# A decoder layer on eight cores: constants loaded behind the first weights, matmul operands padded to 128 rows, more warm-up matmuls

## The chip, the cores and the metric

One Trainium2 chip, all of its 8 cores, each with its own launch of the same program on one of the 8 sequences; the cores don't talk to each other. The metric is the device time in microseconds (us) of the slowest core. Cores 0 to 3 lie on one die, cores 4 to 7 on the other.

## What is computed

A pre-norm decoder layer in fp32, per core a sequence of 128 tokens with 512 features: a Mamba block, cross-attention with 32 query and 8 key/value heads, and a gated low-rank expert layer. The start of it is what the change touches:

```python
def _L0_attn_ref(hidden_states, W_in, conv_w, conv_b, W_x, W_dt, b_dt, A_log, D, W_out):
    proj = hidden_states @ W_in.T
    x, gate = (proj[..., :D_IN], proj[..., D_IN:])            # D_IN = 1024
    xpad = jnp.pad(x, ((0, 0), (K - 1, 0), (0, 0)))           # K = 4
    xc = conv_b
    for j in range(K):
        xc = xc + conv_w[:, j] * xpad[:, j:j + L, :]
    x = jax.nn.silu(xc)
    ssm = x @ W_x.T
    ts, Bm, Cm = (ssm[..., :R], ssm[..., R:R + N], ssm[..., R + N:])   # R = 32, N = 16
    ts, Bm, Cm = rms_forward(ts), rms_forward(Bm), rms_forward(Cm)
    dt = jax.nn.softplus(ts @ W_dt.T + b_dt)
    A = -jnp.exp(A_log.astype(jnp.float32))
    def step(state, inp):
        dt_t, B_t, C_t, u_t = inp
        dA = jnp.exp(dt_t[..., None] * A)
        state = state * dA + (dt_t * u_t)[..., None] * B_t[:, None, :]
        return (state, jnp.einsum('bdn,bn->bd', state, C_t))
    ...
x = x + _L0_attn_ref(_layernorm(x), ...)
x = x + _L0_xattn_ref(_layernorm(x), ctx_4096, ctx_4096, ...)
x = x + _L0_ffn_ref(_layernorm(x), ...)
```

## The kernel before, in words

Five engines run lists of instructions written out by hand, joined by semaphores; each engine keeps its order, so a wait holds up all that is behind it. All loads are issued by SyncE (SP) into one DMA queue, in the order of the program. The 1024 channels of the Mamba block are 8 chunks `c` of 128 partitions.

Loads (L263 to L272): `xres` (the input, two halves), `cst_sb` (88 KB: A_log, the taps, bias and D; 704 bytes a partition), four loads of 512 KB with the weights of the first projection (`w_x_in`, two chunks each, semaphores `win_in`), `wx_sb`, `wdt_sb` (65 rows: 32 of dt weights, 32 unused, the bias in row 64), four loads of 512 KB with the gate weights, `ctx_sb` and a quarter of the key weights. Then SP waits for `ssm_ok` and sends the normalized B and C rows to DRAM (L275 `bc_rows`), issues a further 512 KB of key weights (L276), waits until the rows have landed, and issues five loads that spread four of them each over 128 partitions (L280, `bbc`, `cbc`).

TensorE: 7 warm-up matmuls (L1069), the transposes of the normalized input (`turn_rows(0)`, L1037), then the first projection chunk by chunk (`in_x`, L1063: 4 matmuls a chunk, shown as 8 since a fp32 matmul is two instructions), then `ssm_part(c)` (L1100) as the `u` of each chunk is there, with the gate projection of chunk 0 (`in_gate`, L1091) between chunks 4 and 5, the mean of squares (L1121), two more gate chunks, and after `ssm_ok` the dt matmuls (`dt_part`, L1107, 65 rows) and the spreading matmuls (`spread_rows`, L1137, 64 rows: one column of the identity, broadcast, times the `ssm` rows). After these come gate chunks 3 and 4 to 7.

VectorE: statistics of the input, then at L735 it waits for `cst_sb` and clips A_log, and only then normalizes (`normed`, L717) and copies half of the transposed input (L722); L741 negates `na`; then 24 convolution taps (L751), three a chunk. ScalarE: 1/std (L472, L474), exp of A_log (L485), its half of the transposed copy (L479), the table load for silu (L487, 1.28 us), and then for each chunk the first tap (L492, needs the projection and `cst_sb`) and silu (L497).

After `ssm_ok`: ScalarE and VectorE make dt by softplus (L518 to L524, L783 to L804); GpSimd multiplies dt*u by B (L388 for chunk 0, quarter by quarter, the second of them after the load of `bbc`; L402 for the rest, 14 of 8 states each), VectorE scans (L840) and multiplies by C. GpSimd's L402 row of chunk 2 waits for `dtu1_ok` (L899) of VectorE; from there on to 70 us GpSimd's products set the pace, and then TensorE.

Of the kernel before, what the change touches and what calls it, by code (L numbers as in the profile page):

```python
# [19 lines left out]
P = 128  # L20
SEQ, DM = 128, 512
KT = DM // P
DIN = 1024
NC = DIN // P
NS, RDT = 16, 32
SSM = RDT + 2 * NS
TAPS = 4
BIAS_ROW, DT_ROWS = SSM, SSM + 1
# [17 lines left out]
GATE_COPIES = (0, 2, 4, NC)  # L46
WARM_UPS = 7
WQ_SLOTS, WD_SLOTS, WD_HI_SLOTS = 4, 4, 3
# [14 lines left out]
def bass_decoder(nc, x, cst, w_x_in, w_gate, w_x, w_dt, ctx_t, w_k, w_v, w_out, w_q, w_d, w_a, w_b, w_r, keys, out):  # L63
    ctx = ExitStack()
    with ctx:
        def sb(name, shape, scope=ctx, dtype=F32):
            return scope.enter_context(nc.sbuf_tensor(name, shape, dtype))

        def sem(name):
            return ctx.enter_context(nc.semaphore(name))  # L70
# [14 lines left out]
        wx_sb = sb("wx_sb", [P, NC, SSM])  # L85
        wdt_sb = sb("wdt_sb", [DT_ROWS, DIN])
        win = w_big[:, :].rearrange("p (a c k d) -> p a c k d", a=2, c=NC, k=KT)
# [39 lines left out]
        with ExitStack() as sc:  # L127
# [9 lines left out]
            rms_r = sb("rms_r", [SSM, SEQ], sc)  # L137
            ssm = sb("ssm", [DT_ROWS, SEQ], sc)
            bbc = sb("bbc", [P, NS, SEQ], sc)
# [9 lines left out]
        with ExitStack() as sc:  # L149
# [35 lines left out]

        zero_ok, const_ok, ones_ok, al_ok, ea_ok, na_ok = (sem(n) for n in (
            "zero_ok", "const_ok", "ones_ok", "al_ok", "ea_ok", "na_ok"))

# [72 lines left out]
        def _(eng):  # L261
            for h, cols in enumerate(halves):
                eng.dma_start(xres[:, cols], x[:, cols]).then_inc(x_in[h], 16)  # L263
            eng.dma_start(cst_sb[:, :, :], cst).then_inc(cst_in, 16)
            for k in range(WIN_DMAS):
                eng.dma_start(win[:, 0, WIN_PER * k:WIN_PER * (k + 1)], w_x_in[k]).then_inc(win_in[k], 16)
            eng.dma_start(wx_sb[:, :, :], w_x).then_inc(wx_in, 16)
            eng.dma_start(wdt_sb[:, :], w_dt).then_inc(wdt_in, 16)
            for k in range(WIN_DMAS):
# [196 lines left out]
        def _(eng):  # L466
# [15 lines left out]
            eng.wait_ge(const_ok, 5)  # L482
            rstd_of(0)
            eng.wait_ge(al_ok, 1)
            act(na[:, :, :], na[:, :, :], ACT.Exp).then_inc(ea_ok, 1)  # L485
            xt_copy(0)
            nc.scalar.preload_act_table_set("silu_and_others")  # L487
# [217 lines left out]
        def _(eng):  # L705
# [18 lines left out]


            nc.vector.memset(ssm[BIAS_ROW:BIAS_ROW + 1, :], 1.0).then_inc(ones_ok, 1)

            for h, cols in enumerate(halves):
# [3 lines left out]
            nc.vector.bn_aggr(mv[:, :], x_stats[:, :, :]).then_inc(ln_stat, 1)  # L732

            eng.wait_ge(cst_in, 16)
            nc.vector.tensor_scalar(na[:, :, :], cst_sb[:, :, 0:NS], A_LOG_MAX, None,  # L735
                                    ALU.min).then_inc(al_ok, 1)
            eng.wait_ge(ln_rstd, 1)
            normed()
            xt_copy(0)
            eng.wait_ge(ea_ok, 1)  # L740
# [290 lines left out]
        def _(eng):  # L1031
# [36 lines left out]
            for _ in range(WARM_UPS):  # L1068
                mm(bank[7][:, 0:SEQ], ident[:, :], mask[:, :], start=True, stop=True)  # L1069
            turn_rows(0)  # L1070

            def in_x(c):
# [53 lines left out]
            eng.wait_ge(conv_ok, NC)  # L1126
            eng.wait_ge(ones_ok, 1)
            eng.wait_ge(ssm_ok, 1)
            def spread_rows(i):

                is_c, j = SPREAD[i]
                if i == 2:

                    eng.wait_ge(graw_ok, 1)
                for n in range(PART):
                    row = RDT + NS * is_c + PART * j + n
                    ins = mm(rows_bank[i][:, SEQ * n:SEQ * (n + 1)], ident[0:SSM, row:row + 1].broadcast_to([SSM, P]),  # L1137
                             ssm[0:SSM, :], start=True, stop=True)
                ins.then_inc(rows_full, 1)
# [307 lines left out]
```

## Time and profile before

| | |
|---|---|
| median of 3 runs | 184.65 us (184.6 to 184.74) |
| the profiled execution's own time | 184.9 us |
| its span, slowest core (core 2) | 183.1 us |
| spans of cores 0 to 7 | 181.0, 182.1, 183.1, 181.2, 181.5, 182.6, 178.4, 180.8 us |
| TensorE, VectorE, ScalarE, GpSimd busy on core 2 | 164.7, 109.5, 110.9, 116.8 us |
| chain that ended last, by engine | TensorE 65%, GpSimd 13%, DMA 10%, issue 5%, VectorE 3%, ScalarE 2% |

A row of the timeline or of the chain gives its start in us from the core's first instruction, its length, engine and line, the tile written and read, and how many instructions it stands for; in brackets the idle time of the engine ahead of it and what ended that. Times of cores can be set beside each other, since all run the same list. A busy TensorE is not one at its peak: its matmuls last twice as long at the lower of its two clocks (1.2 and 2.4 GHz), so the granted clock is read beside the busy time.

### The profile page before, as it was taken

To read this page: it belongs to the slowest core of one execution; us is meant where nothing else is said; L and a number is where in the kernel's file an instruction comes from. 1 tells how busy PE (TensorE), PEld (TensorE's weight loads), DVE (VectorE), ACT (ScalarE), POOL (GpSimd) and SP (SyncE) were. 2 spreads that over 40 slices of the span, in tenths; PEclk is the share of its full clock that TensorE was granted. 3 is DMA by queue.
4 is the path that set the end of the run, shared out by engine and by line. 5 is a ranking of instruction groups with operands and counts; after the bars stand their busy time and mean duration, and the time that the engine had idled before them with its cause. 6 is when DMAs were issued, how large, how long until landed. Compare 5 with 4: busy or idle time off the path is not lost.

```text
span 183.1 us, 3211 instructions; the slowest of 8 cores (178.4 to 183.1 us)
## 1 busy us (share of the span) xinstructions
PE 164.7 (90%) x1147; PEld 147.0 (80%) x1147; DVE 109.5 (60%) x226; ACT 110.9 (61%) x306; POOL 116.8 (64%) x88
## 2 busy tenths in 40 slices
PE   5399998766899997999999889999999999999993
PEld 5199887765899985777765879999989898978893
DVE  2317639879999999999934034342342414364662
ACT  2515758773778689778704764966758494854230
POOL 5001406095999999998610689598799969649110
PEclk9958999999579999999999999999999999999999
DMA  5899929999999999940002892019496750000001
GB/s 75 207 307 317 346 60 117 148 266 321 313 340 353 319 331 335 356 174 2 0 0 64 263 315 113 0 23 363 156 349 172 319 231 4 0 0 0 4 0 57
DMA packets 6765, 32.59 MB, mean 178 GB/s; under 512 B 893, under 2 KB 1565, under 8 KB 4190
## 3 DMA queue, kind: packets, MB, share of 16 engines
q1 hardware_dynamic: 6750, 32.39, 56.8%
q8 instruction: 9, 0.15, 0.3%
q14 instruction: 6, 0.05, 0.1%
HBM read 32.11 MB, written 0.28 MB: 177 GB/s over the span
## 4 chain that ended last, share of the span: by engine, by line
PE 65%; POOL 13%; DMA 10%; issue 5%; DVE 3%; ACT 2%; SPq 1%; DVEq 0%
PE bank L1063 20%; PE bank L1197 8%; POOL dbu L402 7%; DMA bbc<-bc_rows 5%; PE bank L1055 5%; PE bank L1057 5%; PE bank L1056 5%; PE bank L1242 4%; DMA w_big<-in_w_x_in 4%; PE bank L1174 4%; PE bank L1213 3%; POOL ch L376 3%; PE bank L1251 2%; PE bank L1091 1%; DVE dt L804 1%
## 5 line engine op out<-in xcount | busy, mean ns | idle before, releaser
L423 POOL TENSOR_TENSOR w_big_lo<-w_big,wd_hi 128x2048 fp32r<-128x2048 f32 (+1 forms) x9 | 36.8, 4094 | 15.6 <-ACT wd_hi L636 15.6
L1197 PEld LDWEIGHTS bank<-ch,ident 128*128 128x128 f32 x256 | 31.8, 197 | 9.3 <-DVE ch L855 4.8
L1197 PE MATMUL bank<-ch,ident 128*128 128x128 f32 x256 | 33.6, 283 | 4.7 <-DVE ch L855 3.4
L402 POOL TENSOR_TENSOR dbu<-dtu,bbc 128x1024 f32<-128x1024 f32 x14 | 33.1, 2373 | 2.5 <-issue 2.5
L1063 PEld LDWEIGHTS bank<-xt,wq_sb 128*128 128x128 f32 x256 | 29.7, 192 | 1.1 <-issue 0.6
L1063 PE MATMUL bank<-xt,wq_sb 128*128 128x128 f32 x256 | 30.1, 275 | 0.3 <-ACT xt L479 0.3
L840 DVE TENSOR_TENSOR_SCAN bank<-bank,dbu 128x512 f32<-128x512 f32 x24 | 28.9, 1218 | 1.4 <-POOL dbu L388 0.9
L565 ACT ACTIVATE bank<-dt,na 128x127 f32<-128x127 f32 x80 | 24.7, 356 | 6.3 <-DVE bank L816 5.6
L628 ACT ACTIVATE pr<-sm,nmx 128x128 f32<-128x128 f32 x32 | 12.5, 390 | 16.0 <-DVE nmx L928 16.0
L565 ACT ACTIVATE bank<-bank,na 128x127 f32<-128x127 f32 x48 | 13.3, 346 | 7.3 <-DVE bank L816 7.2
L855 DVE TENSOR_TENSOR ch<-bank,cbc 128x512 f32<-128x512 f32 x24 | 16.4, 689 | 0.0
L938 DVE TENSOR_TENSOR pt_lo<-bank,pt_hi 128x512 fp32r<-128x512 f32 (+1 forms) x9 | 5.7, 631 | 16.2 <-ACT pt_hi L648 16.2
L636 ACT ACTIVATE wd_hi<-w_big 128x2048 fp32r<-128x2048 f32 x8 | 15.2, 1904 | 0.0
L1055 PE MATMUL bank<-wd_hi,at_hi 128*128 128x512 f32 (+1 forms) x36 | 14.3, 397 | 0.0
L1057 PE MATMUL bank<-w_big_lo,at_hi 128*128 128x512 f32 (+1 forms) x36 | 13.3, 370 | 0.0
L1056 PE MATMUL bank<-wd_hi,at_lo 128*128 128x512 f32 (+1 forms) x36 | 13.2, 368 | 0.0
L924 DVE TENSOR_TENSOR sm<-bank,mask 128x512 f32<-128x512 f32 (+1 forms) x9 | 5.7, 632 | 12.5 <-PE bank L1242 12.5
L346 POOL TENSOR_TENSOR ud<-u,cst_sb 128x256 f32<-128x256 f32 x4 | 2.5, 617 | 16.2 <-ACT u L497 16.2
L1063 PE MATMUL bank<-xt,w_big 128*128 128x128 f32 x64 | 10.1, 335 | 2.1 <-DMA w_big<-in_w_x_in 2.1
L448 POOL TENSOR_TENSOR pr<-pr,rcp 128x512 f32<-128x512 f32 (+1 forms) x9 | 8.5, 950 | 5.1 <-DVE rcp L933 5.1
L1063 PEld LDWEIGHTS bank<-xt,w_big 128*128 128x128 f32 x64 | 9.9, 249 | 2.4 <-DMA w_big<-in_w_x_in 2.4
L376 POOL TENSOR_TENSOR ch<-ch,cbc 128x512 f32<-128x512 f32 x8 | 10.5, 1309 | 1.4 <-DVE ch L840 1.4
(158 smaller groups left out, 319.3 us busy)
## 6 DMA issues: line engine op xcount, KB each, us to landing
w_big<-in_w_d SPq DMA_DIRECT2D x8, 1024.0 KB, 12.3
wq_sb<-in_w_q SPq DMA_DIRECT2D x8, 1024.0 KB, 14.5
w_big<-in_w_x_in SPq DMA_DIRECT2D x4, 512.0 KB, 8.6
w_big<-in_w_gate SPq DMA_DIRECT2D x4, 512.0 KB, 13.3
w_kv<-in_w_k SPq DMA_DIRECT2D x4, 512.0 KB, 11.4
wo_sb<-in_w_out SPq DMA_DIRECT2D x1, 2048.0 KB, 18.0
w_kv<-in_w_v SPq DMA_DIRECT2D x1, 2048.0 KB, 26.6
w_kv<-in_w_a SPq DMA_DIRECT2D x1, 1024.0 KB, 6.4
```

The lines of the kernel that those rows point to most:

```text
L376: nc.gpsimd.tensor_tensor(states_of, states_of, cbc[:, PART * j:PART * (j + 1), :].rearrange("p n t -> p (n t)"), ALU.mult).then_inc(chp_f ...
L402: nc.gpsimd.tensor_tensor(dbu[:, i % DBU_SLOTS, :].rearrange("p (n t) -> p n t", n=2 * PART), dtu[:, c, None, :].broadcast_to([P, 2 * PART ...
L423: nc.gpsimd.tensor_tensor(wd_lo[:, s, heads], wd_sb[:, s, heads], wd_hi[:, g % WD_HI_SLOTS, heads].bitcast(F32), ALU.subtract).then_inc(wd ...
L565: last = act(bank[q % 4][:, SEQ * n + 1:SEQ * (n + 1)], source, ACT.Exp, scale=na[:, c, PART * j + n:PART * j + n + 1])
L636: act(wd_hi[:, g % WD_HI_SLOTS], wd_sb[:, g % WD_SLOTS], ACT.Copy).then_inc(wd_hi_ok, 1)
L840: nc.vector.tensor_tensor_scan(to, bank[q % 4], dbu[:, q // 2 % DBU_SLOTS, COLS * (q % 2):COLS * (q % 2 + 1)], 0.0, ALU.mult, ALU.add).the ...
L855: nc.vector.tensor_tensor(ch[:, q % CH_SLOTS, :], bank[q % 4], cbc[:, PART * j:PART * (j + 1), :].rearrange("p n t -> p (n t)"), ALU.mult) ...
L1055: mm(to, w_hi, m_hi, start=first, stop=False)
L1056: mm(to, w_lo, m_hi, start=False, stop=False)
L1057: return mm(to, w_hi, m_lo, start=False, stop=last)
L1063: ins = mm(to, w(k), m(k), start=k == 0, stop=k == KT - 1)
L1197: ins = mm(to, ident[:, :], ch[:, q % CH_SLOTS, SEQ * n:SEQ * (n + 1)], start=False, stop=q % PARTS == PARTS - 1 and n == PART - 1)
```

## The change

- SP issues `cst_sb` behind the first of the four weight loads of the first projection, not ahead of it.
- VectorE's wait for `cst_sb` and the clipping of A_log move behind `normed()` and `xt_copy(0)`; ScalarE's exp of A_log moves behind its `xt_copy(0)`, and so stands between that copy and the table load for silu.
- The warm-ups are 10 and not 7, identity times identity and not identity times the mask (half of which holds -1e30), and 4 more follow the transposes.
- `wdt_sb` and `ssm` get 128 rows; VectorE clears rows 64 to 127 of both first and then sets row 64 of `ssm` to one; the dt load waits for the clearing. The dt and the spreading matmuls take 128 rows.

```diff
--- before.py
+++ after.py
@@ -44,7 +44,7 @@
 UNIT = 2
 UNITS = NC // UNIT
 GATE_COPIES = (0, 2, 4, NC)
-WARM_UPS = 7
+WARM_UPS, MORE_WARM_UPS = 10, 4
 WQ_SLOTS, WD_SLOTS, WD_HI_SLOTS = 4, 4, 3
 DBU_SLOTS, CH_SLOTS = 3, 8
 KEEP_WARM = 6
@@ -83,7 +83,7 @@
         wq_sb = sb("wq_sb", [P, WQ_SLOTS, HPG, KT, DK])
         wo_sb = sb("wo_sb", [P, NC, DM])
         wx_sb = sb("wx_sb", [P, NC, SSM])
-        wdt_sb = sb("wdt_sb", [DT_ROWS, DIN])
+        wdt_sb = sb("wdt_sb", [P, DIN])
         win = w_big[:, :].rearrange("p (a c k d) -> p a c k d", a=2, c=NC, k=KT)
 
         wd_sb = w_big[:, :].rearrange("p (s h m) -> p s h m", s=WD_SLOTS, h=HPG)
@@ -135,7 +135,7 @@
             sq = sb("sq", [SSM, SEQ], sc)
             rms_ln = sb("rms_ln", [SSM, SEQ], sc)
             rms_r = sb("rms_r", [SSM, SEQ], sc)
-            ssm = sb("ssm", [DT_ROWS, SEQ], sc)
+            ssm = sb("ssm", [P, SEQ], sc)
             bbc = sb("bbc", [P, NS, SEQ], sc)
             cbc = sb("cbc", [P, NS, SEQ], sc)
             dbu = sb("dbu", [P, DBU_SLOTS, 2 * COLS], sc)
@@ -183,8 +183,8 @@
         wa_in, wb_in, wr_in, keys_in = (sem(n) for n in ("wa_in", "wb_in", "wr_in", "keys_in"))
         stored = sems("stored", 2)
 
-        zero_ok, const_ok, ones_ok, al_ok, ea_ok, na_ok = (sem(n) for n in (
-            "zero_ok", "const_ok", "ones_ok", "al_ok", "ea_ok", "na_ok"))
+        zero_ok, const_ok, ones_ok, wdt_zero, al_ok, ea_ok, na_ok = (sem(n) for n in (
+            "zero_ok", "const_ok", "ones_ok", "wdt_zero", "al_ok", "ea_ok", "na_ok"))
 
         x_mv, ln_mv, ln_stat, ln_log, ln_rstd, mean_ok, xn_ok = (sem(n) for n in (
             "x_mv", "ln_mv", "ln_stat", "ln_log", "ln_rstd", "mean_ok", "xn_ok"))
@@ -261,11 +261,13 @@
         def _(eng):
             for h, cols in enumerate(halves):
                 eng.dma_start(xres[:, cols], x[:, cols]).then_inc(x_in[h], 16)
-            eng.dma_start(cst_sb[:, :, :], cst).then_inc(cst_in, 16)
             for k in range(WIN_DMAS):
                 eng.dma_start(win[:, 0, WIN_PER * k:WIN_PER * (k + 1)], w_x_in[k]).then_inc(win_in[k], 16)
+                if k == 0:
+                    eng.dma_start(cst_sb[:, :, :], cst).then_inc(cst_in, 16)
             eng.dma_start(wx_sb[:, :, :], w_x).then_inc(wx_in, 16)
-            eng.dma_start(wdt_sb[:, :], w_dt).then_inc(wdt_in, 16)
+            eng.wait_ge(wdt_zero, 1)
+            eng.dma_start(wdt_sb[0:DT_ROWS, :], w_dt).then_inc(wdt_in, 16)
             for k in range(WIN_DMAS):
                 eng.dma_start(win[:, 1, WIN_PER * k:WIN_PER * (k + 1)], w_gate[k]).then_inc(gate_in[k], 16)
             eng.dma_start(ctx_sb[:, :, :], ctx_t).then_inc(ctx_in, 16)
@@ -481,9 +483,9 @@
             nc.scalar.preload_act_table_set("natural_log_exp_and_others")
             eng.wait_ge(const_ok, 5)
             rstd_of(0)
+            xt_copy(0)
             eng.wait_ge(al_ok, 1)
             act(na[:, :, :], na[:, :, :], ACT.Exp).then_inc(ea_ok, 1)
-            xt_copy(0)
             nc.scalar.preload_act_table_set("silu_and_others")
 
             def first_tap(c):
@@ -723,6 +725,9 @@
                                       bank[1][:, 0:2 * SEQ]).then_inc(xt_dve, 1)
 
 
+            nc.vector.memset(ssm[BIAS_ROW:, :], 0.0).then_inc(ones_ok, 1)
+            nc.vector.memset(wdt_sb[BIAS_ROW:, :], 0.0).then_inc(wdt_zero, 1)
+            eng.wait_ge(ones_ok, 1)
             nc.vector.memset(ssm[BIAS_ROW:BIAS_ROW + 1, :], 1.0).then_inc(ones_ok, 1)
 
             for h, cols in enumerate(halves):
@@ -731,12 +736,12 @@
             eng.wait_ge(x_mv, 2)
             nc.vector.bn_aggr(mv[:, :], x_stats[:, :, :]).then_inc(ln_stat, 1)
 
+            eng.wait_ge(ln_rstd, 1)
+            normed()
+            xt_copy(0)
             eng.wait_ge(cst_in, 16)
             nc.vector.tensor_scalar(na[:, :, :], cst_sb[:, :, 0:NS], A_LOG_MAX, None,
                                     ALU.min).then_inc(al_ok, 1)
-            eng.wait_ge(ln_rstd, 1)
-            normed()
-            xt_copy(0)
             eng.wait_ge(ea_ok, 1)
             nc.vector.tensor_scalar(na[:, :, :], na[:, :, :], -1.0, None, ALU.mult).then_inc(na_ok, 1)
 
@@ -1066,8 +1071,10 @@
 
             eng.wait_ge(const_ok, 5)
             for _ in range(WARM_UPS):
-                mm(bank[7][:, 0:SEQ], ident[:, :], mask[:, :], start=True, stop=True)
+                mm(bank[7][:, 0:SEQ], ident[:, :], ident[:, :], start=True, stop=True)
             turn_rows(0)
+            for _ in range(MORE_WARM_UPS):
+                mm(bank[7][:, 0:SEQ], ident[:, :], ident[:, :], start=True, stop=True)
 
             def in_x(c):
                 eng.wait_ge(win_in[c // WIN_PER], 16)
@@ -1124,7 +1131,7 @@
 
             eng.wait_ge(wdt_in, 16)
             eng.wait_ge(conv_ok, NC)
-            eng.wait_ge(ones_ok, 1)
+            eng.wait_ge(ones_ok, 2)
             eng.wait_ge(ssm_ok, 1)
             def spread_rows(i):
 
@@ -1134,8 +1141,8 @@
                     eng.wait_ge(graw_ok, 1)
                 for n in range(PART):
                     row = RDT + NS * is_c + PART * j + n
-                    ins = mm(rows_bank[i][:, SEQ * n:SEQ * (n + 1)], ident[0:SSM, row:row + 1].broadcast_to([SSM, P]),
-                             ssm[0:SSM, :], start=True, stop=True)
+                    ins = mm(rows_bank[i][:, SEQ * n:SEQ * (n + 1)], ident[:, row:row + 1].broadcast_to([P, P]),
+                             ssm[:, :], start=True, stop=True)
                 ins.then_inc(rows_full, 1)
 
             for k in range(UNITS):
```

## Rows read from the trace of the kernel before

**Rows 1.** Cores: span from first to last instruction, mean granted TensorE clock
```profile
core 2: 183.1 us, clock 0.961
core 3: 181.2 us, clock 0.991
...
core 5: 182.6 us, clock 0.998
core 6: 178.4 us, clock 0.981
```

**Rows 2.** Chain that ended last, core 2: start us, us, what held it
```profile
2.19 7.33 DMA w_big<-in_w_x_in
9.56 10.06 PE bank L1063 x64
...
25.06 1.40 DMA bc_rows<-ssm
26.48 9.73 DMA bbc<-bc_rows
...
46.03 2.36 POOL dbu L402
```

**Rows 3.** Timeline, core 2, 0 to 20 us: start us, us, engine, line, what [idle before it]
```profile
1.72 0.42 SPq L264 DMA_DIRECT2D cst_sb<-in_cst  x1
...
1.99 3.21 PE L1069 MATMUL bank<-mask,ident 128*128 128x128 f32 x14 [1.99 <-POOL mask L328]
...
6.05 0.23 DVE L735 TENSOR_SCALAR na<-cst_sb 128x128 f32<-128x128 f32 x1 [1.51 <-DMA cst_sb<-in_cst]
...
6.31 0.31 ACT L485 ACTIVATE na<-na 128x128 f32<-128x128 f32 x1 [1.15 <-DVE na L735]
...
6.66 0.76 PE L1037 MATMUL bank<-ident,xn 128*128 128x128 f32 x4 [1.46 <-DVE xn L717]
...
7.53 1.28 ACT L487 ACT_TABLE_LOAD   x1
...
11.73 0.46 ACT L492 ACTIVATE conv<-bank,cst_sb 128x128 f32<-128x128 f32 x1 [2.92 <-PE bank L1063]
```

**Rows 4.** Stretches of 1 us, core 2: TensorE busy (instructions), granted clock, DMA share, GB/s
```profile
9.00:10.00 1.00, 0.44 (x2) 0.50 1.03 274
...
15.00:16.00 1.00, 1.00 (x11) 0.93 0.98 246
```

**Rows 5.** Timeline, core 6, 0 to 46 us: the fastest core
```profile
7.12 7.41 PE L1063 MATMUL bank<-xt,w_big 128*128 128x128 f32 x64 [0.65 <-DMA w_big<-in_w_x_in]
...
8.38 0.46 ACT L492 ACTIVATE conv<-bank,cst_sb 128x128 f32<-128x128 f32 x1 [0.51 <-PE bank L1063]
...
16.43 1.16 PE L1091 MATMUL bank<-xt,w_big 128*128 128x128 f32 x8 [0.66 <-DMA w_big<-in_w_gate]
...
20.71 0.33 SPq L275 DMA_DIRECT2D bc_rows<-ssm  x1
...
41.42 2.35 POOL L402 TENSOR_TENSOR dbu<-dtu,bbc 128x1024 f32<-128x1024 f32 x1 [2.51 <-issue]
```

**Rows 6.** Timeline, core 3, 22 to 46 us: VectorE beside GpSimd
```profile
22.32 0.33 SPq L275 DMA_DIRECT2D bc_rows<-ssm  x1
...
29.45 0.43 DVE L788 SCALAR_TENSOR_TENSOR wq_sb<-wq_sb 128x256 f32<-128x256 f32 x1
...
31.78 2.55 POOL L388 TENSOR_TENSOR dbu<-dtu,bbc 128x512 f32<-128x512 f32 x2 [2.52 <-DMA bbc<-bc_rows]
...
33.23 1.38 DVE L788 SCALAR_TENSOR_TENSOR wq_sb<-wq_sb 128x256 f32<-128x256 f32 x1
...
44.25 2.36 POOL L402 TENSOR_TENSOR dbu<-dtu,bbc 128x1024 f32<-128x1024 f32 x1 [2.51 <-issue]
```

**Rows 7.** Costliest groups (the page), weight loads of 128 rows: busy, mean ns, idle
```profile
L1063 PEld LDWEIGHTS bank<-xt,wq_sb 128*128 128x128 f32 x256 | 29.7, 192 | 1.1 <-issue 0.6
```

**Rows 8.** Instructions of line 1107, core 2: ns min/median/max
```profile
L1107 PEld LDWEIGHTS bank<-ssm,wdt_sb x16: 186/192/192, 25.2 to 26.8; 65*128 65x128 f32 x16
```

## The prediction

> **What bounds the kernel now.** I read the cores first, then the chain of waits of the slowest core, then timelines of its first 50 us beside those of faster cores. The time is that of the slowest core: core 2 takes 183.1 us and core 6 178.4, in one and the same program [rows 1]. The reader should see where these 4.7 us arise. On every core there is one GpSimd product, the L402 row of chunk 2, that waits for VectorE. It starts at 46.03 us on core 2 [rows 2], 41.42 on core 6 [rows 5] and 44.25 on core 3 [rows 6]; from there to the end it takes 183.1 - 46.03 = 137.07, 178.4 - 41.42 = 136.98 and 181.2 - 44.25 = 136.95 us. So the tail is rigid at 137.0 us, and whatever the change does must show in the start of that product, which I call T. The dt matmuls, the spreading and the projection matter only as far as they move T on the slowest core.
>
> Next step back: B, when the normalized B and C rows leave (L275). B is 25.06 on core 2 [rows 2], 20.71 on core 6 [rows 5], 22.32 on core 3 [rows 6]. T - B is 20.97, 20.71 and 21.93. So this stage is nearly rigid too, and of the 4.6 us between cores 2 and 6, 4.35 lie ahead of B.
>
> Ahead of B: F, the first convolution tap (L492), is 11.73 on core 2 [rows 3] and 8.38 on core 6 [rows 5]. B - F is 13.33 on core 2, and 12.33 on core 6, of which 0.66 is a wait for gate weights at 16.43 [rows 5], so 11.67 where nothing is in the way. The missing 1.66 us are the clock: core 2 ran the first chunks at a granted clock of 0.50 and came back to full speed in the 16th us [rows 4]. Its 64 projection instructions took 10.06 us [rows 2], against 7.41 on core 6 [rows 5]. Core 2 had fallen to the 1.2 GHz level after it had had nothing but the transposes to do between the end of the warm-ups (1.99 + 3.21 = 5.20) and 9.56 [rows 2, 3].
>
> And S, the start of the projection: 9.56 on core 2, ended by the load of the first weights [rows 2], 7.12 on core 6 [rows 5].
>
> **The change part by part.** *Constants behind the first weights.* The load of the weights is issued 0.47 us earlier (at 1.72 and not 2.19 [rows 2, 3]) and has 88 KB less ahead of it. I put its landing at 8.7 on core 2 (0.47 for the issue, 0.3 for 88 KB at 274 GB/s [rows 4]), between 9.56, no gain, and core 6's 7.12 [rows 5]. The constants now come after it. The input, the constants and the first weights are the same bytes as before, and all of them had landed by 9.56 on core 2. So I take 9.5 for the constants. From below: before they landed 6.05 - 1.72 = 4.33 us after issue [rows 3], and now 512 KB lie ahead, 1.9 us at 274 GB/s [rows 4]: 2.19 + 4.3 + 1.9 = 8.4. From above: if the second weight load, which is right behind, shares the queue with them, 1.9 us more, 11.4.
>
> *What waits for the constants.* ScalarE now has exp of A_log between its transposed copy and the silu table load, and the first tap stands behind both. So F is not S plus a projection, but the landing plus VectorE's clip and ScalarE's exp (6.05 to 6.62, 0.57 us [rows 3]) plus the table load of 1.28 [rows 3], with hops 1.9 us in all. Before, this lay under the wait for the weights (the table load began at 7.53 [rows 3], long before F); that cover is now gone. F = 9.5 + 1.9 = 11.4 on core 2, against 11.73: this gain is only 0.3. Core 6 by the same sum: 7.12 + 1.9 = 9.0, later than its 8.38, with room: its T was 4.6 us ahead of core 2's. VectorE's `normed()` no longer waits for the constants; this brings the transposes forward by up to 1 us, hidden under the longer warm-ups.
>
> *Warm-ups.* 7 took 3.21 us (14 instructions, 0.23 each [rows 3]). Ten take 4.6, to 6.6 at the latest; the transposes 0.76 more [rows 3], to 7.4; then 4 more, 8 instructions of 0.12 (7.41 / 64 [rows 5]) to 0.23, to 8.3 or 9.2. S can't be earlier than that: core 6 loses 1 to 2 us at S, core 2 at most 0.9 of what it won. Is it paid? F has to wait for the constants anyway; S plus the 1.26 us from S to F at full speed (core 6, 8.38 - 7.12 [rows 5]) is 10.5 at the worst, under 11.4. Hidden, and 0.9 us of cover. What they buy is the clock: nearly no idle time between 2.0 and S, where the row had 0.9 to 2 us of work in 4.4.
>
> *B.* With the clock at full level and TensorE ahead of VectorE, B = F + 11.67 = 23.1 on core 2 (core 6 had to wait for the gate weights at 16.43; core 2's would be wanted at F + 7.4 = 18.8, so no wait), against 25.06. Gain 2.0: 0.3 from F, 1.66 from the clock.
>
> *128 rows.* 16 dt and 24 spreading instructions. A weight load takes 192 ns with 65 rows [rows 8] and 192 with 128 rows [rows 7], so I price this at 0. From both sides: no trace of before shows the same matmul with either count; bounded by 40 times the 6 ns between the least and the median of these loads [rows 8], 0.24 us for or against. It may also help to keep the clock up in the idle stretch that follows; I count nothing for it.
>
> *Clearing on VectorE* of 64 x 1024 and 64 x 128: 128 elements took 0.23 with its fixed part [rows 3], so at most 1.8 + 0.3 us from 0.9, ready at 3.1, about when the input arrives; SP reaches the dt load only after 5 us, so its new wait is met and nobody behind it waits. Cover gone, it costs the first statistics up to 0.3 us, which the warm-ups hide. The later negation of `na` stays ahead of VectorE's first tap, and still comes 1.3 us before it.
>
> *T and the end.* T = B + 20.97 = 44.1 on core 2. Core 5, the second slowest [rows 1], gains less and ends below. Span 44.1 + 137.0 = 181.1; the profiled execution took 184.9 for a span of 183.1, so 1.8 around it: 182.9. That execution was 0.25 above the median of 184.65; against the median, **182.7 us**.
>
> **Rivals.** (a) *Constants early.* They land at 8.4, F is 10.5 (then S holds it), B 22.2, T 43.2: 181.8. For it: the queue seems hardly loaded that early. About 181 to 182.
>
> (b) *The clock is not won.* The warm-ups are as wide as before, and the change would not do what it says. Then B - F stays 13.33: B = 24.7, T = 45.7, 184.3. Against it: the present 7 already brought core 2 to full speed, for the transposes took 0.76 for 4 [rows 3]; and even a cold start would have a lead of nearly 3 us over VectorE.
>
> (c) *VectorE beside GpSimd.* On core 3 the `bbc` load landed early relative to B (31.78 - 22.32 = 9.5 us, against 26.48 + 9.73 - 25.06 = 11.15 on core 2 [rows 2, 6]). GpSimd's two L388 products then ran over VectorE's L788, which took 1.38 and not 0.43 [rows 6], and T - B became 21.93. If that befalls core 2, T is 23.1 + 21.9 = 45.0, and the time 183.6. The Trainium skill says on the page "SBUF — State Buffer", in "Who interferes with whom", that a VectorE instruction with two SBUF inputs is blocked for its whole length by a GpSimd instruction that reads SBUF and came first. By that rule an earlier load costs time; the trace agrees, 0.95 us a piece on L788.
>
> (d) *The queue decides.* The five spreading loads are slow everywhere (`bbc` took 9.73 us [rows 2]) and all cores now issue them at nearly the same moment. If the one on core 2 lands at 36.2 as before, T stays 46.0 and the time is 184.6: no change.
>
> (e) *Slower: late constants.* If they trail behind the second weight load, F passes 13.4 (B = F + 11.67 = 25.06 is the point from which this decides), a landing after 11.5. With the load at 12.0, T is 46.5 and the time 185.2. Against it: it takes 2.5 us more than the time by which the same bytes had landed.
>
> **How the numbers follow.** The forecast 182.7 (about 182 to 183.5) gets 0.48; (a) 0.15; (b) 0.11; (c) 0.09; (d) 0.09; (e) 0.08. A measurement of this kernel can tell 0.2% from no change, here 0.37 us. Faster by more (below 184.28): the forecast, (a), (c) and most of (b), 0.80. Within: (d) and the rest of (b), 0.12. Slower: (e), 0.08. The range takes in all but (d), (e) and the lower edge of (a): 181.2 to 184.4.
>
> **What would show it.** Right: warm-ups to about 6.5 and projection on core 2 from 8.3 to 9.2 in 7.4 us at clock 1.00; L735 at about 9.5, then exp, table load and first tap in that order with nothing between; B near 23.1; L402 near 44; tail 137.0. Wrong: a first tap held by the projection and not by the table load (a); a clock of 0.50 in the projection (b); L788 over 1.2 us (c); L388 of the second quarter waiting for `bbc` at 36 (d); L735 after 11.5 (e). If the tail is not 137.0, the ground of the whole sum is gone.

## The result, and the profile after

The kernel with the change takes 0.9897 of the time before, 95% interval 0.9853 to 0.9941: the means of the compared runs are 182.82 and 184.72 us, a gain of 1.9 us. On the median of 184.65 that is 182.75; the forecast was 182.7. The profiled execution took 182.23 us for a span of 180.3, so 1.9 us lie around the span.

In some executions of all these kernels, 32 of the 77 with at most 7 warm-ups and 68 of the 81 with 10 or more (2 of 13 before and 4 of 13 after in the first measurement; no run shows why), cores of one die or both ran at a mean granted clock near 0.84 and the time was 194 to 203 us; they are left out of all ratios and spans. So nine of the twelve kernels below have no ratio, only readings of the undisturbed cores, those with a mean clock above 0.93.

The spans, one row for each core, against 183.1 for the slowest before [rows 1]:

```profile
core 2: 178.9 us, clock 0.988
core 3: 179.5 us, clock 0.990
...
core 5: 178.8 us, clock 0.990
core 6: 179.3 us, clock 0.990
core 7: 180.3 us, clock 0.991
```

Core 7 is the slowest now. Its chain of waits (start, length, what held it) answers to [rows 2]:

```profile
3.13 10.17 DMA w_big<-in_w_x_in
13.34 4.10 PE bank L1068 x32
17.44 1.24 PE bank L1107 x10
18.67 1.09 PE bank L1098 x8
...
22.88 2.21 DMA bc_rows<-ssm
25.11 6.72 DMA bbc<-bc_rows
...
43.42 2.35 POOL dbu L404
```

B is 22.88 against 25.06, T 43.42 against 46.03, and the tail 180.3 - 43.42 = 136.88. The first row is new: the chain begins with the third of the four weight loads of the projection, not the first. The same core's timeline answers to [rows 3] and [rows 5]:

```profile
1.23 0.91 DVE L729 MEMSET wdt_sb<- 64x1024 f32 x1 [0.16 <-issue]
...
1.98 3.91 PE L1074 MATMUL bank<-ident 128*128 128x128 f32 x20 [1.98 <-POOL mask L330]
...
5.73 0.60 PE L1042 MATMUL bank<-ident,xn 128*128 128x128 f32 x4
...
6.17 1.06 PE L1077 MATMUL bank<-ident 128*128 128x128 f32 x8
...
8.74 3.84 PE L1068 MATMUL bank<-xt,w_big 128*128 128x128 f32 x32 [1.52 <-DMA w_big<-in_w_x_in]
8.93 0.23 DVE L743 TENSOR_SCALAR na<-cst_sb 128x128 f32<-128x128 f32 x1 [2.13 <-DMA cst_sb<-in_cst]
9.19 0.31 ACT L488 ACTIVATE na<-na 128x128 f32<-128x128 f32 x1 [2.65 <-DVE na L743]
9.51 1.28 ACT L489 ACT_TABLE_LOAD   x1
...
10.81 1.38 ACT L494 ACTIVATE conv<-bank,cst_sb 128x128 f32<-128x128 f32 x3
...
13.34 4.10 PE L1068 MATMUL bank<-xt,w_big 128*128 128x128 f32 x32 [0.76 <-DMA w_big<-in_w_x_in]
```

The reader should see three things. The constants land at 8.93, and exp, table load and first tap follow with nothing between, so F = 10.81 = 8.93 + 1.88. The projection runs at full pace from its first instruction (32 in 3.84 us, 0.12 each; core 2 before needed 10.06 for 64). And it stops for 0.76 us in the middle, for weights. Core 2's stretches of 1 us show the same pace; their columns are the length, the busy time and the instructions of TensorE, of its weight loads, of VectorE, ScalarE and GpSimd, then the granted clock, the DMA share and GB/s. TensorE made 11 instructions from 9 to 10, where before it made 2 in its 0.44 us of work, at a granted clock of 0.50.

```profile
9.00:10.00 1.00, 1.00 (x11) 1.00 (x10) 0.23 (x1) 0.98 (x2) 0.00 (x0) 1.00 1.03 315
15.00:16.00 1.00, 1.00 (x10) 0.88 (x10) 1.00 (x5) 0.66 (x2) 0.14 (x1) 1.00 0.97 221
```

**A coordinate that the prediction lacked.** Call G the start of the gate matmuls of chunk 0 (L1098, before L1091). On all eight cores of both profiled executions, and on every undisturbed core of the twelve below, B - G is 4.27 or 4.28 us: core 6 before has 16.43 and 20.71 [rows 5], core 7 after 18.60 and 22.88. And where the gate weights are there, G is the end of the projection plus 1.16 to 1.17: 9.56 + 10.06 + 1.17 = 20.79 on core 2 before, 17.44 + 1.16 = 18.60 on core 7 after. G is on TensorE; F is not in it.

| profiled execution, median of 8 cores (latest) | S | F | G | B | T |
|---|---|---|---|---|---|
| before | 8.80 | 10.98 (11.73) | 19.11 (20.79) | 23.39 (25.06) | 44.39 (46.03) |
| after | 8.34 | 10.43 (11.71) | 17.51 (18.60) | 21.79 (22.88) | 42.44 (43.42) |

### The profile page after: what moved, and what is told of

It is laid out like the page before. It is cut to its first block, busy times and chain, and to the rows that moved or that the text cites. A ratio compares the mean times of both kernels' runs of the same rounds, so it can differ in the third digit from the quotient of the medians.

```text
span 180.3 us, 3241 instructions; the slowest of 8 cores (177.7 to 180.3 us)
## 1 busy us (share of the span) xinstructions
PE 162.7 (90%) x1161; PEld 145.0 (80%) x1161; DVE 111.2 (62%) x228; ACT 110.8 (61%) x306; POOL 116.9 (65%) x88
## 4 chain that ended last, share of the span: by engine, by line
PE 62%; POOL 14%; DMA 11%; issue 5%; DVE 3%; ACT 2%; SPq 1%; DVEq 0%; POOLq 0%
PE bank L1068 17%; PE bank L1204 8%; POOL dbu L404 7%; DMA w_big<-in_w_x_in 6%; PE bank L1060 5%; PE bank L1062 5%; PE bank L1061 5%; PE bank L1249 4%; PE bank L1181 4%; DMA bbc<-bc_rows 4%; PE bank L1220 3%; POOL ch L378 3%; PE bank L1258 2%; POOL dbu L390 1%; PE bank L1098 1%
## 5 line engine op out<-in xcount | busy, mean ns | idle before, releaser
L1204 PEld LDWEIGHTS bank<-ch,ident 128*128 128x128 f32 x256 | 30.9, 191 | 11.0 <-DVE ch L860 6.4
L1204 PE MATMUL bank<-ch,ident 128*128 128x128 f32 x256 | 33.1, 279 | 5.9 <-DVE ch L860 4.5
L1098 PE MATMUL bank<-xt,w_big 128*128 128x128 f32 x64 | 10.0, 318 | 2.5 <-ACT cbc L579 2.5
L1098 PEld LDWEIGHTS bank<-xt,w_big 128*128 128x128 f32 x64 | 9.2, 227 | 3.2 <-ACT cbc L579 2.7
## 6 DMA issues: line engine op xcount, KB each, us to landing
w_kv<-in_w_v SPq DMA_DIRECT2D x1, 2048.0 KB, 23.1
```

The costliest lines, as they stand in the source:

```text
L1098: ins = mm(g_bank[n][:, SEQ * at:SEQ * (at + 1)], win[:, 1, c, k, :], xt[:, k, :], start=k == 0, stop=k == KT - 1)
L1204: ins = mm(to, ident[:, :], ch[:, q % CH_SLOTS, SEQ * n:SEQ * (n + 1)], start=False, stop=q % PARTS == PARTS - 1 and n == PART - 1)
```

## The experiments

One profiled execution shows how; for how much, each experiment has many executions, with the span of each core. The table gives the mean span of the undisturbed cores over all executions, with the standard error from resampling whole executions. Executions in which all eight cores count and the others differ little in it: 180.94 and 181.08 us before, 179.26 and 179.28 in the first measurement of the kernel after, but 179.81 and 180.29 with 7 warm-ups. This is the mean core, not the slowest, which lies 1.6 us higher (182.64 before, 180.88 after, where all eight count).

| kernel | cores | mean span, us | ratio of times, interval |
|---|---|---|---|
| before, three batches | 264 | 180.99 ± 0.08 | 1 |
| before, constants moved only | 44 | 180.18 ± 0.11 | 0.9958 (0.992 to 0.9996) |
| before, more warm-ups only | 26 | 179.71 ± 0.19 | |
| after, 7 warm-ups and none behind | 86 | 179.93 ± 0.16 | 0.9951 (0.9912 to 0.9991) |
| the same, table load early | 44 | 179.83 ± 0.16 | 0.9994 (0.996 to 1.0028) |
| after, 10 warm-ups and none behind | 32 | 179.32 ± 0.20 | |
| after | 114 | 179.28 ± 0.08 | 0.9897 (0.9853 to 0.9941) |
| after, table load early | 20 | 179.16 ± 0.29 | |
| after, constants first again | 24 | 179.72 ± 0.28 | |
| after, constants one load later | 22 | 179.69 ± 0.22 | |
| after, 65 and 64 rows | 46 | 179.77 ± 0.12 | |
| after, warm-ups on the mask | 50 | 178.88 ± 0.11 | |
| after, key weights behind | 28 | 179.24 ± 0.24 | |

### Which part pays

*Warm-ups taken back to 7.*

```diff
-WARM_UPS, MORE_WARM_UPS = 10, 4
+WARM_UPS, MORE_WARM_UPS = 7, 0
```

> The changed kernel with 7 warm-up matmuls ahead of the transposes and none behind them (operands as changed). S is the start of the projection, F the first tap, B the departure of the B and C rows, T the GpSimd product of chunk 2. Theory (the warm-ups buy the clock): F stays with the landing of the constants, median 10.4 us as in the changed kernel, but some cores run their first chunks at the 1.2 GHz level, B - F goes from a median of 11.3 to 12 to 13, B and the time rise by 0.7 to 1.5 us: ratio to the kernel before 0.994 to 0.998. Rival (F is held by the constants and the lead of TensorE over VectorE hides a slow projection): B - F stays under 11.7 and the ratio at 0.990.

Ratio 0.9951 (0.9912 to 0.9991). By the ratios half of the gain is gone, by the mean spans 0.65 of 1.71 us. Core 7, the slowest (181.6), has the slow start again; first its timeline, then a stretch of 1 us:

```profile
6.02 1.12 PE L1042 MATMUL bank<-ident,xn 128*128 128x128 f32 x4 [0.68 <-DVE xn L719]
...
8.87 9.67 PE L1068 MATMUL bank<-xt,w_big 128*128 128x128 f32 x64 [1.73 <-DMA w_big<-in_w_x_in]
```

```profile
10.00:11.00 1.00, 1.00 (x7) 1.00 (x7) 0.00 (x0) 0.97 (x1) 0.00 (x0) 1.00 0.98 342
```

Four of eight cores make 4 projection instructions in their first us and not 9 to 11 (after: none; before: six). Core 7's projection takes 9.67 us instead of 7.4, and G is 8.87 + 9.67 + 1.17 = 19.71.

*Constants moved, nothing else, in the kernel before.* SP's order and the two orders that go with it on VectorE and ScalarE:

```diff
-            eng.dma_start(cst_sb[:, :, :], cst).then_inc(cst_in, 16)
             for k in range(WIN_DMAS):
                 eng.dma_start(win[:, 0, WIN_PER * k:WIN_PER * (k + 1)], w_x_in[k]).then_inc(win_in[k], 16)
+                if k == 0:
+                    eng.dma_start(cst_sb[:, :, :], cst).then_inc(cst_in, 16)
```

> The kernel before with only the constants moved: issued behind the first weights, with VectorE's clip behind the transposed copy and ScalarE's exp in front of the silu table load. 7 warm-ups on the mask, 65 rows. Theory (the move brings TensorE's work and the first tap forward, each part of the change gives about half, rows and operand nothing): S a median of 7.8 and F 10.3 as with 7 warm-ups in the changed kernel, B 22.2, ratio 0.993 to 0.997, equal to the 0.995 of the changed kernel with 7 warm-ups. Rival (the 128 rows or the identity operand carry part of that): ratio 0.998 or more.

Ratio 0.9958 (0.992 to 0.9996), mean span 0.8 us below before. S is 7.97 in the median against 8.80, which is the 0.8. But the slow start stays on five of eight cores; on the slowest, core 3 (181.8), the timeline has

```profile
8.62 9.97 PE L1064 MATMUL bank<-xt,w_big 128*128 128x128 f32 x64 [0.65 <-DMA w_big<-in_w_x_in]
8.76 0.23 DVE L739 TENSOR_SCALAR na<-cst_sb 128x128 f32<-128x128 f32 x1 [0.34 <-DMA cst_sb<-in_cst]
```

This kernel and the one with 7 warm-ups differ by the padding, the clearing and the operand of the warm-ups: 180.18 ± 0.11 against 179.93 ± 0.16, ratios 0.9958 and 0.9951. No gain of these can be told from none.

*More warm-ups, nothing else, in the kernel before.*

```diff
-WARM_UPS = 7
+WARM_UPS, MORE_WARM_UPS = 10, 4
...
-                mm(bank[7][:, 0:SEQ], ident[:, :], mask[:, :], start=True, stop=True)
+                mm(bank[7][:, 0:SEQ], ident[:, :], ident[:, :], start=True, stop=True)
             turn_rows(0)
+            for _ in range(MORE_WARM_UPS):
+                mm(bank[7][:, 0:SEQ], ident[:, :], ident[:, :], start=True, stop=True)
```

> The kernel before with the 10 and 4 warm-ups of the changed one on the identity, and nothing else changed. Theory (the clock is most of the gain): S as before, a median of 8.8, every core at the full clock in its first chunks, F = S + 1.3 = 10.1 in place of 11.0, B - F 11.7 to 12.3: B 22.0 and the ratio 0.989 to 0.993. Rival (the warm-ups need the earlier weights to matter): B 23 or later, ratio 0.997 to 1.0.

All eight cores start at full pace, F is S + 1.15 to 1.26 (8.39 and 9.56 in the median), and the mean span is 1.3 us below before. With the constants' 0.8 that would make 2.1; both together give 1.7. Core 5 is the slowest undisturbed one (182.8), and it shows what full pace does not help against. Its timeline:

```profile
8.40 3.75 PE L1063 MATMUL bank<-xt,w_big 128*128 128x128 f32 x32
...
14.13 5.47 PE L1063 MATMUL bank<-xt,w_big 128*128 128x128 f32 x32 [1.98 <-DMA w_big<-in_w_x_in]
```

It waited 1.98 us for the third load, and then its second half took 5.47 and not 3.8. Core 3 waited longer, 2.65 us, and its second half kept full pace, at a granted clock of 1.00:

```profile
13.91 3.84 PE L1063 MATMUL bank<-xt,w_big 128*128 128x128 f32 x32 [2.65 <-DMA w_big<-in_w_x_in]
```

*The other way round: constants first again, in the kernel after,* with their two orders.

```diff
+            eng.dma_start(cst_sb[:, :, :], cst).then_inc(cst_in, 16)
             for k in range(WIN_DMAS):
                 eng.dma_start(win[:, 0, WIN_PER * k:WIN_PER * (k + 1)], w_x_in[k]).then_inc(win_in[k], 16)
-                if k == 0:
-                    eng.dma_start(cst_sb[:, :, :], cst).then_inc(cst_in, 16)
```

> The changed kernel with the constants back ahead of the first weights, and VectorE's clip and ScalarE's exp back ahead of the transposes. Theory (the move gives nearly nothing, since what the earlier weights win is spent on the table load behind the constants): S back to a median of 8.8, F = S + 1.3 = 10.1 as the clock is full, no later than the 10.4 of the changed kernel; B within 0.4 us of its 21.8, ratio 0.988 to 0.992. Rival (the move is the gain): F at 11 or more, ratio 0.996 or higher.

S 8.72 in the median; F 9.98, as S + 1.25, where the kernel after has 10.43. So F came earlier, and the mean span is 179.72 ± 0.28, not below 179.28. The late core was core 4 (182.8): first weights at 10.80 after 2.99 us of waiting, 10 instructions from 11 to 12, then 6 to 7 a us at a granted clock of 0.50 up to 15. In this place the move of the constants is worth 0.4 ± 0.3 us, which is barely told from nothing. So the warm-ups pay in both places (1.3 and 0.65 us), the constants clearly in one only (0.8).

*Ten warm-ups, none behind the transposes.*

```diff
-WARM_UPS, MORE_WARM_UPS = 10, 4
+WARM_UPS, MORE_WARM_UPS = 10, 0
```

> The changed kernel with the 10 warm-ups ahead of the transposes and none behind them. Theory (what counts is that TensorE is at the full clock when the projection starts): the transposes run at full clock on nearly all cores, as with 14; since TensorE then idles for 1 to 2 us up to the projection, a core whose weights land after 9 us may fall back; S is up to 1 us earlier on cores with early weights, with no effect on F. B within 0.3 us of the changed kernel, ratio 0.989 to 0.992. Rival (the 4 behind the transposes are what keeps the clock): half of the cores start at 4 instructions in the first us and not 9 to 11, ratio 0.994 to 0.997.

All cores are at full pace at S (7 to 9 instructions in the first us, where a slow start has 4), mean span 179.32 ± 0.20: the 4 behind bring nothing that shows. Without them S comes earlier, 7.61 in the median against 8.34, and that doesn't show in the span either. The three ahead of the transposes do the work.

### What the first tap decides

If B follows from F, as the prediction had it, then taking exp and its wait out from ahead of the table load must move B.

```diff
             xt_copy(0)
-            eng.wait_ge(al_ok, 1)
-            act(na[:, :, :], na[:, :, :], ACT.Exp).then_inc(ea_ok, 1)
             nc.scalar.preload_act_table_set("silu_and_others")
...
             nc.scalar.preload_act_table_set("natural_log_exp_and_others")
+            eng.wait_ge(al_ok, 1)
+            act(na[:, :, :], na[:, :, :], ACT.Exp).then_inc(ea_ok, 1)
```

(VectorE's negation of `na` moves behind the convolution with it.)

> The changed kernel with ScalarE's exp of A_log and VectorE's negation moved behind the convolution, so that the silu table is loaded before the constants land; the first tap then waits for the constants and the projection alone. S, F, B, T as in the other runs. Theory (exp and table load stand on the path, 1.9 us behind the landing): F comes to the later of landing + 0.1 and S + 1.3, a median of 9.7 and not 10.4, and VectorE's first tap with it; B falls by 0.3 to 0.7 us only, as the landing of the second to fourth weights and of the first gate weights (17.5) is next; ratio to the kernel before 0.985 to 0.989. Rival (the table load is hidden by TensorE's own time anyway): B and ratio as in the changed kernel, 0.990.

F is 9.33 in the median, S + 1.15 to 1.26 on seven cores, 1.1 us earlier than after. B is not: 21.10 to 21.97 on three undisturbed cores and 24.82 on the fourth, core 2. That one had waited until 10.33 for its first weights, and then, for all of its 14 warm-ups, made 6 to 7 instructions a us at a granted clock of 0.50 from 11 to 14. Mean span 179.16 ± 0.29 against 179.28. The same edit with 7 warm-ups has a ratio:

```diff
-WARM_UPS, MORE_WARM_UPS = 10, 4
+WARM_UPS, MORE_WARM_UPS = 7, 0
...
-            eng.wait_ge(al_ok, 1)
-            act(na[:, :, :], na[:, :, :], ACT.Exp).then_inc(ea_ok, 1)
             nc.scalar.preload_act_table_set("silu_and_others")
```

> The changed kernel with 7 warm-ups and the exp of A_log behind the convolution, so that the silu table is loaded before the constants land. Theory (on cores at the full clock the table load holds F, on the others the projection does): F comes to the later of landing + 0.1 and S + 1.3 (full clock) or S + 2.2 (half clock), a median of 9.3 and not 10.3, but B gains less than 0.4 us, as half-speed projections and the landing of later weights hold it: ratio 0.992 to 0.995 beside 0.995 with 7 warm-ups. Rival (F is what decides): B falls by the whole 1 us, ratio 0.989 or less.

Ratio 0.9994 (0.996 to 1.0028). Against the 7 warm-ups alone, F's median is 9.15 and not 10.33; G's is 17.89 and 17.90, B's 22.17 and 22.17. F moved by 1.2 us and B by nothing. (The loads came otherwise too, S at 7.45 and not 7.78, so the medians alone prove little; with B - G at 4.28 on every core they do.) The slowest core, core 1 (182.5), had S at 6.49, the earliest but one of its eight, and shows why that didn't help:

```profile
6.49 4.21 PE L1068 MATMUL bank<-xt,w_big 128*128 128x128 f32 x32 [0.19 <-DMA w_big<-in_w_x_in]
...
8.00 0.46 ACT L492 ACTIVATE conv<-bank,cst_sb 128x128 f32<-128x128 f32 x1 [0.41 <-PE bank L1068]
...
13.68 5.47 PE L1068 MATMUL bank<-xt,w_big 128*128 128x128 f32 x32 [2.98 <-DMA w_big<-in_w_x_in]
```

Its stretch from 14 to 15, and at the end of its chain of waits the load again:

```profile
14.00:15.00 1.00, 1.00 (x7) 1.00 (x7) 0.00 (x0) 0.00 (x0) 0.00 (x0) 0.50 0.97 322
```

```profile
3.13 10.51 DMA w_big<-in_w_x_in
13.68 5.47 PE bank L1068 x32
```

*Constants one load later,* from the other side.

```diff
-                if k == 0:
+                if k == 1:
                     eng.dma_start(cst_sb[:, :, :], cst).then_inc(cst_in, 16)
```

> The changed kernel with the constants behind the second load of projection weights, not the first. Theory (F is the landing of the constants plus 1.9 us): the constants land 1.5 to 2 us later, a median of 10.3, F is 12.2, B rises by 1.2 to 1.8 us to 23.3, ratio 0.996 to 1.0: the gain is gone, and the first weights land no earlier than in the changed kernel. Rival (the constants do not hold the path): B within 0.4 us of 21.8, ratio 0.990.

They land at 9.94 in the median, 1.4 us later, and F is 11.82. On undisturbed core 4 F is 11.63, yet B is 21.78, as early as the median after. But it is at the edge:

```profile
11.63 1.51 ACT L494 ACTIVATE conv<-bank,cst_sb 128x128 f32<-128x128 f32 x4
...
12.12 6.49 DVE L756 SCALAR_TENSOR_TENSOR conv<-bank,cst_sb,conv 128x127 f32<-128x127 f32 x24 [1.54 <-ACT conv L494]
...
18.59 0.87 PE L1107 MATMUL bank<-u,wx_sb 128*64 128x128 f32 x6
18.64 0.31 ACT L499 ACTIVATE u<-conv 128x128 f32<-128x128 f32 x1 [0.33 <-DVE conv L756]
```

VectorE does its 24 taps without a pause, the last `u` is there at 18.95 = F + 7.32, and TensorE starts on it at 19.08, 1.58 behind G (17.50), as on every undisturbed core. So F still decided nothing 5.87 us ahead of G; by an estimate from the same rows it would if it were less than 7.32 - 1.58 = 5.74 ahead. On the eight cores after it is 6.4 to 7.8 ahead. Core 5's timeline:

```profile
10.69 0.23 DVE L743 TENSOR_SCALAR na<-cst_sb 128x128 f32<-128x128 f32 x1 [3.75 <-DMA cst_sb<-in_cst]
...
12.57 1.50 ACT L494 ACTIVATE conv<-bank,cst_sb 128x128 f32<-128x128 f32 x4
...
19.76 1.16 PE L1098 MATMUL bank<-xt,w_big 128*128 128x128 f32 x8 [1.56 <-DMA w_big<-in_w_gate]
```

F at 12.57 didn't hold it: TensorE waited 1.56 us for the gate weights. The mean span, 179.69 ± 0.22, is 0.4 ± 0.23 above after, so a loss is possible but not established.

### Rows, operands and the queue

*65 and 64 rows again.*

```diff
-        wdt_sb = sb("wdt_sb", [P, DIN])
+        wdt_sb = sb("wdt_sb", [DT_ROWS, DIN])
...
-                    ins = mm(rows_bank[i][:, SEQ * n:SEQ * (n + 1)], ident[:, row:row + 1].broadcast_to([P, P]),
-                             ssm[:, :], start=True, stop=True)
+                    ins = mm(rows_bank[i][:, SEQ * n:SEQ * (n + 1)], ident[0:SSM, row:row + 1].broadcast_to([SSM, P]),
+                             ssm[0:SSM, :], start=True, stop=True)
```

(`ssm` too, and the clearing and its waits go.)

> The changed kernel with the dt and spreading matmuls on 65 and 64 rows as before, without the clearing of rows and the wait for it. Theory (128 rows cost and give nothing): S, F and B as in the changed kernel, dt matmuls the same length, ratio 0.988 to 0.992. Rival (the padding keeps the clock up over the idle stretch that follows): on some cores the clock falls to 0.5 in gate chunks 4 to 7, which take 5.4 us and not 3.8, T - B rises from a median of 20.55 by 0.3 to 1 us, ratio 0.993 to 0.996.

The matmuls cost the same. The dt line with 128 rows in the kernel after, then with 65 here, ns min/median/max:

```profile
L1114 PE MATMUL bank<-ssm,wdt_sb x16: 275/275/347, 21.9 to 23.7; 128*128 128x128 f32 x16
```

```profile
L1110 PE MATMUL bank<-ssm,wdt_sb x16: 275/275/348, 21.8 to 23.6; 65*128 65x128 f32 x16
```

The mean span is 0.5 us above after, 179.77 ± 0.12. In the profiled execution that lies ahead of any of these matmuls: G is 18.1 in the median of the six undisturbed cores against 17.51, with projections stopped up to three times for weights, 0.2 to 0.7 us each. So it isn't their duration. Whether the edit causes it, through where the tiles lie or through what VectorE and SP no longer do at the start, or whether the loads came otherwise in that batch, is open; it wasn't tried further.

*Warm-ups on the mask operand.*

```diff
-                mm(bank[7][:, 0:SEQ], ident[:, :], ident[:, :], start=True, stop=True)
+                mm(bank[7][:, 0:SEQ], ident[:, :], mask[:, :], start=True, stop=True)
```

> The changed kernel with the mask (half zeros, half -1e30) as the moving operand of all 14 warm-ups, as before the change. Theory (what the operand holds doesn't matter, how many there are does): the same granted clocks, S, F and B as in the changed kernel, ratio 0.988 to 0.992. Rival (the nearly all zero operand is what lets the clock stay up): stretches at 0.5 in the projection come back, ratio 0.995 or higher.

All cores at full pace at S, as after; mean span 178.88 ± 0.11, 0.4 below after. Zeros in the operand bring no time that shows. What makes these 0.4, or the 0.5 of the kernel before this one, isn't known, so I hold differences of up to 0.5 us in this table as no evidence of a cause; the 0.8 and 1.3 of the two parts stand above that.

*Key weights behind the spreading loads,* for rival (d):

```diff
-            eng.dma_start(wk_sb[:, 2:4], w_k[0, :, 2:4]).then_inc(wk_in[1], 16)
             eng.wait_ge(bc_out, 16)
...
+            eng.dma_start(wk_sb[:, 2:4], w_k[0, :, 2:4]).then_inc(wk_in[1], 16)
             for p in (2, 3):
```

> The changed kernel with the 512 KB of key weights issued behind the spreading loads, not ahead of them. Theory (they land by the queue): B as in the changed kernel, the first bbc load lands 1.5 to 2 us earlier relative to B; where GpSimd's second product had waited for it, T - B shrinks from 20.6 to 20.0 at best, and where that product now runs over VectorE's L793 (0.43 us alone) this takes 1.4 us and T - B grows to 21 to 22: ratio 0.988 to 0.994. Rival (GpSimd and VectorE do not disturb each other): L793 stays at 0.43 and T - B falls to 19.6 on all cores, ratio 0.985.

On the two undisturbed cores the first `bbc` load has landed 5.5 and 8.9 us after B, against 8.7 to 10.8 on the eight cores after. On core 6, with the 5.5, GpSimd's second product no longer waits for it. T didn't come with it: T - B is 20.59 and 21.39, mean span 179.24 ± 0.24 against 179.28. On these two cores the queue isn't what decides T.

*The kernel after once more,* beside these.

> The changed kernel once more, beside the other runs of this call. Theory: S, F, B and T as in its first profile within what the landing of the loads differs from one execution to the next (medians of S 8.3, F 10.4, B 21.8, T 42.4), all cores at the full clock in the projection, ratio 0.987 to 0.993. Rival (the first result was an accident of the landings): medians of B above 22.5, ratio 0.996 or more.

Mean span 179.36 ± 0.17 against 179.26 ± 0.09 in the first measurement; all cores at full pace at S, constants at 8.03, F at 9.91, B 21.71 and 21.82 on the undisturbed cores.

## Why the prediction was right, and where it wasn't

**The bound: right.** The tail is 136.88 to 137.06 us on the eight cores after, and all of the gain is ahead of T.

**The landing and F: right in form.** Forecast for core 2: weights 8.7, constants 9.5. Measured on core 2: projection from 8.19, constants 8.70; over all cores the constants land between 7.40 and 9.83. F is their landing plus 1.87 to 1.89 on all eight (10.81 = 8.93 + 1.88 on core 7), as the term of 1.9 said. Neither the sign of (a) nor that of (e) came on the slowest core: its first tap follows the table load. But the landing at 8.93 lies midway between the 9.5 of the sum and the 8.4 of (a), and F at 10.81 is nearer to the 10.5 of (a) than to 11.4.

**The clock: right, and on every core of this execution.** Six cores of eight had started the projection at 4 instructions a us, none does now, so (b) fell, and taking the warm-ups back alone brought the slow start back on four cores. Full pace isn't won for good: with 14 warm-ups core 2 (table load early) and core 4 (constants first) fell to 0.50 behind waits of 1.98 and 2.99 us for their first weights, and needed 9.04 us for the projection. The size forecast was 1.66 us on core 2; the slowest core's projection went from 10.06 to 8.70 with a 0.76 wait in it, so 2.1 us from the pace, less what the wait takes.

**B = F + 11.67: this step failed,** though B came out near (22.88 against 23.1). The 11.67 was a difference of two ends that hang on the same start on core 6: there F was S + 1.26 and B, less the 0.66 of waiting, S + 12.93 by way of TensorE, since 7.41 + 1.17 + 4.28 = 12.86. When the constants push F away from S, B doesn't follow. Core 1 after has it plainly in its timeline:

```profile
9.56 7.41 PE L1068 MATMUL bank<-xt,w_big 128*128 128x128 f32 x64 [1.41 <-DMA w_big<-in_w_x_in]
...
11.71 1.28 ACT L494 ACTIVATE conv<-bank,cst_sb 128x128 f32<-128x128 f32 x3
...
18.13 1.16 PE L1098 MATMUL bank<-xt,w_big 128*128 128x128 f32 x8
...
22.41 0.33 SPq L277 DMA_DIRECT2D bc_rows<-ssm  x1
```

F is 11.71, B 22.41, the difference 10.70; by the prediction it would have been 23.38. S + 12.86 gives 22.42. The kernels with the table load early, and with the constants later, are the proof: F moved by 1.2 us with G in place, and by 1.4 the other way without holding G, though on core 4 there it came to the edge.

**No wait for weights: failed too, and it hid the first failure.** The right form, with my own S of 8.7 and no wait, gives B = 8.7 + 12.86 = 21.6, T = 42.5, a span of 179.5 and by the same steps a median of 181.1, 1.6 us under the forecast. On core 7, whose S was 8.74, B came 1.3 us later than that, at 22.88: 0.76 of it is a wait for the third load, which I had ruled out, and 0.5 that the halves of the projection took 3.84 and 4.10 us and not 7.41 together. On core 2 a wait for the gate weights came, 0.29 us, with G at 17.51. The two errors nearly cancelled at B.

**T = B + 20.97: too long by 0.4.** It is 20.54 on core 7 and 20.55 in the median, against 20.99 before. What shortened it is open: it is 20.28 with 65 rows, 19.76 with 10 warm-ups and none behind, 21.00 with the constants moved only.

**The closeness of 182.7 to 182.75 is partly luck.** For this execution the sum gave a span of 181.1 and a time of 182.9; measured are 180.3 and 182.23, with 0.2 us of the 0.8 at B, 0.4 between B and T and 0.1 in the tail. That span is nearer to (a), whose T of 43.2 makes 180.2. The compared runs have a mean of 182.82, 0.6 above this execution, and so the number came out. (By the prediction's own steps (e) makes 185.1, not 185.2; nothing hangs on it.)

**A fixed slowest core: not so.** The next bound, named by the runs: the landing of the later weight loads, which varies from core to core and execution to execution. The slowest core is one where a load comes late (core 7 after, core 1 with the early table load, core 5 with the warm-ups alone). That is why it isn't core 2 for good, which I had treated as fixed.

**The warm-ups' length: too long, at no cost.** Ten ended at 5.89 (1.98 + 3.91) and not 6.6, the four behind at 7.23 and not 8.3 or more, so S could come before 8.3: 7.36 on core 4.

**128 rows at nothing: right for the matmuls** (275 and 192 ns either way). That padding may help to keep the clock up: not so. The four gate chunks behind the spreading take 5.47 us and not 3.84 on six of eight cores after, against three before (with 65 rows in the kernel after, three of six), at a granted clock of 0.50, here on core 7 and in a stretch of core 1:

```profile
31.06 5.47 PE L1098 MATMUL bank<-xt,w_big 128*128 128x128 f32 x32 [2.46 <-ACT cbc L579]
```

```profile
31.00:32.00 1.00, 1.00 (x7) 1.00 (x6) 0.96 (x3) 1.00 (x4) 0.00 (x0) 0.50 0.92 178
```

It costs nothing that shows, since T - B is 20.55 in the median after and 20.99 before.

**Clearing on VectorE: hidden, as priced.** 0.91 us for 64x1024 where I allowed 1.8; done at 2.3, ahead of the input.

**(c) VectorE beside GpSimd: there, not decisive.** Core 3 after has T - B = 21.26, and its timeline shows the rival's mark:

```profile
30.02 2.55 POOL L390 TENSOR_TENSOR dbu<-dtu,bbc 128x512 f32<-128x512 f32 x2 [1.84 <-DMA bbc<-bc_rows]
30.50 0.95 DVE L788 TENSOR_SCALAR wq_sb<-wq_sb 128x256 f32<-128x256 f32 x1
31.48 1.37 DVE L793 SCALAR_TENSOR_TENSOR wq_sb<-wq_sb 128x256 f32<-128x256 f32 x1
```

L793 takes 1.37 beside L390 and 0.42 alone; L788, with one input, 0.95 against 0.36. The Trainium skill, page "SBUF — State Buffer", section "Who interferes with whom", names both: two-input VectorE instructions, and `tensor_scalar` when it runs in a two-port mode. The trace agrees in both; in which mode L788 ran it doesn't show. But T - B was 20.99 before in the median and no more than 21.26 after, so this rival had no part in the time.

## What to carry to other kernels

Before a sum is hung on a marker, ask whether two markers are in a chain or only fall together: of F and B, both followed S, and one experiment that moves F alone separates them. A warm-up is judged by the instructions per us in the first stretch of the real work, on every core. Its price in TensorE's time didn't show here (S came 0.7 us later with the four behind, at the same mean span), but by the counts given with the result it has to be weighed over all executions. When a start-up stage is tightened, the next bound is the load that is issued third or fourth; read the slowest core of several executions, since which core that is changes.

## What the runs showed of the hardware

- A half-pace TensorE isn't always shown by the granted clock. In the kernel with 7 warm-ups core 7 made 7 instructions from 10 to 11 at a granted clock of 1.00; in the kernel after core 1 made 7 from 31 to 32 at 0.50. The count of instructions shows both, 11 being full pace.
- Behind a wait for weights in the middle of the projection 32 instructions took 5.47 us on two cores, at a granted clock of 0.50 (2.98 us of waiting on core 1 with 7 warm-ups and the early table load, 1.98 on core 5 with the warm-ups alone), but 3.84 at a granted clock of 1.00 on core 3 with the warm-ups alone, behind 2.65. The wait alone doesn't tell which comes. Behind 0.76 us (core 7 after) the clock stayed at 1.00.
- Clearing 64x1024 fp32 took VectorE 0.91 us, half of what I had scaled from a 128-element instruction.
- A fp32 matmul with 65 and with 128 rows took the same 275 ns, its weight load the same 192.
